# More constant products at the start, row-sum copies behind the key stage, and the first column sums ahead of a key turn

**Profiler page.** How to read it: one execution, slowest core, us unless ns; L and a number is a source line. 1 busy time by engine, 2 the same in 40 slices (tenths; PEclk the granted TensorE clock), 3 DMA queues, 4 the chain that set the end, 5 groups by cost and what they waited for, 6 DMA issues and landing times.

```text
span 612.7 us, 10420 instructions
## 1 busy us (share of the span) xinstructions
PE 586.7 (96%) x2991; PEld 283.6 (46%) x2992; DVE 450.8 (74%) x1072; ACT 401.8 (66%) x1116; POOL 276.0 (45%) x218
## 2 busy tenths in 40 slices
PE   7999999999999999999799999989999999999996
PEld 5554444444444444443254455444545444446542
DVE  4888885566678787888798999879998454647522
ACT  4889244554555587878999999979998244544100
POOL 0390013344430156555988888868787000002442
PEclk8999999999999999999999999999999999999999
DMA  8922102443321099887899999999999676441211
GB/s 297 418 82 69 70 0 87 171 172 145 134 98 70 9 192 227 176 226 120 170 181 197 184 188 180 190 210 178 188 181 186 184 245 260 158 191 67 88 55 70
DMA packets 181086, 96.70 MB, mean 158 GB/s; under 512 B 170544, under 2 KB 171696, under 8 KB 177200
## 3 DMA queue, kind: packets, MB, share of 16 engines
q1 hardware_dynamic: 179504, 91.95, 61.7%
q0 software_dynamic: 960, 3.15, 1.6%
q10 hardware_dynamic: 576, 1.05, 0.6%
HBM read 52.08 MB, written 2.10 MB: 88 GB/s over the span
## 4 chain that ended last, share of the span: by engine, by line
PE 55%; DVE 15%; ACT 14%; issue 7%; DMA 6%; POOL 1%; SPq 0%; DVEq 0%; ACTq 0%; POOLq 0%
PE bank L1359 51%; ACT arena L787 4%; DMA arena<-arena 3%; ACT arena L782 2%; ACT bank L565 2%; DMA arena<-in_stream 2%; DMA arena<-in_ffn_scale 2%; PE bank L1591 1%; PE bank L1706 1%; DVE arena L1209 1%; DVE ln_st L864 1%; DVE arena L1048 1%; DVE arena L860 1%; DVE arena L1109 1%; DVE arena L1013 1%
## 5 line engine op out<-in xcount | busy, mean ns | idle before, releaser
L1359 PE MATMUL bank<-arena 128*128 128x512 f16 (+1 forms) x2436 | 540.2, 380 | 15.4 <-DMA arena<-arena 7.0
L1359 PEld LDWEIGHTS bank<-arena 128*128 128x128 f16 (+1 forms) x2436 | 236.3, 98 | 297.9 <-issue 14.5
L500 POOL TENSOR_TENSOR arena<-arena 128x512 f16<-128x512 f32 x128 | 149.0, 1164 | 35.9 <-ACT arena L782 30.7
L1209 DVE CUSTOM_DVE_ANT_0 arena<-bank,arena 128x512 f32<-128x512 f32 x128 | 87.8, 686 | 14.0 <-PE bank L1359 8.9
L787 ACT ACTIVATE arena<-arena,lift 128x512 f32<-128x512 f32 x128 | 91.5, 715 | 5.5 <-DVE lift L1212 3.8
L860 DVE SCALAR_TENSOR_TENSOR arena<-arena 128x512 f16<-128x512 f32 (+1 forms) x104 | 72.7, 749 | 29.2 <-ACT arena L545 28.7
L782 ACT ACTIVATE arena<-arena 128x512 f16<-128x512 f32 x128 | 78.7, 616 | 2.0 <-DMA arena<-arena 2.0
L545 ACT ACTIVATE arena<-arena 128x512 f16<-128x512 f32 (+1 forms) x100 | 55.8, 616 | 34.3 <-PE bank L1359 19.9
L490 POOL TENSOR_TENSOR arena<-arena 128x512 f16<-128x512 f32 x32 | 45.0, 1407 | 63.1 <-DVE arena L1128 63.1
L565 ACT ACTIVATE bank<-bank 128x128 f32<-128x128 f32 x192 | 50.4, 263 | 19.5 <-PE bank L1359 16.3
L470 POOL TENSOR_TENSOR arena<-arena 128x1024 f32<-128x1024 f32 x11 | 25.9, 2353 | 45.2 <-ACT arena L661 45.2
(11 more groups left out here) (155 smaller groups left out, 480.6 us busy)
## 6 DMA issues: line engine op xcount, KB each, us to landing
arena<-in_stream SPq DMA_DIRECT2D x28, 1024.0 KB, 5.0
arena<-in_ffn_scale SPq DMA_DIRECT2D x11, 768.0 KB, 4.7
arena<-in_ffn_int SPq DMA_DIRECT2D x11, 512.0 KB, 3.4
arena<-arena SPq DMA_TRANSPOSE x160, 3.4
arena<-in_nat SPq DMA_DIRECT2D x2, 1024.0 KB, 9.8
arena<-in_stream ACTq DMA_DIRECT2D x4, 256.0 KB, 5.6
arena<-in_x SPq DMA_DIRECT2D x1, 1024.0 KB, 7.4
x_rows<-arena SPq DMA_DIRECT2D x4, 256.0 KB, 2.0
```

The source lines that it names most:

```text
L500: nc.gpsimd.tensor_tensor(p_nat[u][:, S2:2 * S2], xn[:, (u + 2) % 4, :], p_nat[u][:, 0:S2], ALU.subtract).then_inc(p_lo, 1)
L1209: nc.vector.tensor_tensor_reduce(xn[:, (u + 2) % 4, :], bank[u % 4][:], mask[:, u % 2, :], -1.0, BIG, ALU.add, ALU.min, nmax[:, u % 4, 0:1 ...
L1359: mm = nc.tensor.matmul(out_ap, w, m, start=start and n == 0, stop=stop and n == 3 * len(pairs) - 1, skip_group_check=True)
```

**Timings so far.**

- median of three runs: 613.63 us (613.23 to 615.96)
- profiled execution, its own time: 614.45 us
- its span: 612.7 us
- TensorE busy: 586.7 us (96%)
- VectorE busy: 450.8 us (74%)
- ScalarE busy: 401.8 us (66%)
- GpSimd busy: 276.0 us (45%)
- mean granted TensorE clock: 0.997

**Task.**

```python
x = x + fake_quant(layernorm(x)) @ fake_quant(ctx)       # 8-bit levels, then a product
x = x + ffn(layernorm(x))                                # 4-bit weights, silu(a) * b, hidden 1376
x = x + cross_attention(layernorm(x), ctx)               # 32 heads, 8 key heads of 128, RMS norm on q and k
x = x + one_of_8_experts(layernorm(x))                   # the expert with the highest gate
```

**Modification.** It raises the first run of constant products from 54 to 80, and puts 2, 2 and 8 of them behind the first three quarters of the first key product, where 6 stood behind the third. It moves the four row-sum copies of ScalarE from the steps of the key stage's second half to behind the last four key tiles, one behind each. It issues the column sums of the first half of the context ahead of key turn 14 and not behind it.

```diff
             for i in range(8):
                 k_step(1, i)
                 v_cut_piece(i)
-                if i in (1, 2, 3, 5):
-                    sum_row([1, 2, 3, 5].index(i))
             for i in range(4, 8):
                 k_tail(1, i, i % 2)
+                sum_row(i - 4)
...
                     pe.wait_ge(ones_set, 1)
-                    warm_up(54)
+                    warm_up(80)
                     pe.wait_ge(first_lo, 1)
...
-                        if n == 0 and c == C - 2:
-                            warm_up(6)
+                        if n == 0 and c < C - 1:
+                            warm_up([2, 2, 8][c])
...
             turn_q1(0)
             turn_q1(1)
+            sum_columns(0)
             norm_turn(14, 2)
-            sum_columns(0)
             sum_columns(1)
             norm_turn(15, 3)
```

**Estimate beforehand.** TensorE was taken to bound the stretch; start 1.1, copies 0.7 and column sums 0.6 us sum to 2.4 us, counted as 2.3 us at the end of 613.6. Forecast 611.3 us, range 609.3 to 613.3.

**Effect.** New time over old: 0.9966, so close to no change.

The median of 22 runs is 610.57 us after the change and 612.64 us before (22 runs as well, the three known ahead of the prediction among them). The ratio is 0.9966, with a 95% interval of 0.9958 to 0.9973: 2.1 us (0.34%) faster.

| | before | after |
|---|---|---|
| profiled execution, its own time | 614.45 us | 611.56 us |
| its span | 612.7 us | 609.8 us |
| TensorE busy | 586.7 us | 589.3 us |
| mean granted TensorE clock | 0.997 | 0.995 |

What follows compares the result with a forecast made beforehand.

Steps and rivals of the forecast that it cites:

- What bounds the stage: Start through key stage: TensorE bounds it, so earlier starts, a higher clock or lost idle gaps there reach the end.
- The start, 1.1 us: Before and in the first product: more constant products hold the clock; 1.55 us less 0.3 and 0.15, so 1.1 us.
- The copies, 0.7 us: Late key stage: moving ScalarE's copies removes TensorE's 1.12 us gap, part returns before the next turn; 0.7 us net.
- The column sums, 0.6 us: Key stage's second gap, 1.32 us, waiting for VectorE: first column sums of about 0.85 us fill it; 0.6 us gained.
- The sum: Whole kernel: 1.1 + 0.7 + 0.6 = 2.4 us, counted as 2.3 us at the end.
- the bad case: Start and last key tile: clock still falls and a sum copy delays the tile, giving 614.6 us; no chance given.
- the two prices: Added constant products at half clock on the path, 0.6 us; a sum copy delaying the last key tile, 0.7 us.

**Why the prediction was right in its sum and wrong in its terms.**

The prediction was 2.3 us faster (611.3 us, counted from a median of three runs of 613.6 us); the measured gain is 2.1 us (610.57 against 612.64 us, ratio 0.9966, 0.9958 to 0.9973). The main cause of the gain is that the two moves on ScalarE and TensorE close two waits of TensorE at the end of the key stage. Made without the new constants, they gave 0.9964 (0.9953 to 0.9976), all of the gain. The constants made alone gave 1.0005 (0.9992 to 1.0018), nothing.

- **What bounds the stage: right.** It said that TensorE bounds the stretch and that a gain made there is kept. In the trace, TensorE's second value product starts 2.82 us earlier, and so does its next turn of tokens, 20 us on (at 88.96 us before and 86.14 after). With two statistics of VectorE put behind its context cuts, on top of the whole change, the key stage ended 1.23 us later and the kernel became about 1.1 us slower (ratio 0.9984 and not 0.9966, with intervals that just touch).
- **The start, 1.1 us: this step failed.** It said that the clock would hold, which was right in all three traces with 80 constants, and that 1.1 us of it would reach the end. Measured alone it gave nothing (ratio 1.0005, 0.9992 to 1.0018), at most 0.5 us. It had the overlap wrong. The fifth key product needs the second context half, whose lo parts VectorE finished at 20.90 us before and 20.26 after. TensorE finishes its fourth product 1.5 us earlier and then waits 0.84 us, so the first key turn gains only 0.66 us. Of these, 0.28 us come from inputs that landed earlier in that execution and not from the change. The profile of before showed no wait there, because the slow first product hid it: 0.1 us was all that separated the last lo part (20.90) from the product (about 21.0).

  It also took the fall of the clock for the rule, and it is one case of two: with 54 constants the clock fell in two of four traces. Where it held, TensorE waited ahead of the fifth product as well (0.81 and 1.08 us), so more constants gain nothing. Where it fell, VectorE's lo parts came 0.35 to 0.73 us later, counted from its fourth lo part of the first operands, and no more than that can be won ahead of the first key turn. That these two together make the median's zero is argued from single traces; how often the clock falls over all runs was not measured. Both moves with 40 constants, so that the clock fell, gave 0.9974 instead of 0.9964, but those 0.6 us lie outside the profiled span (the spans have the same median, 608.8 us) and are no price of the clock.

  The 26 constants also took 2.26 us and not 1.4 us (7.27 less 5.01), since TensorE came to its full pace later in that execution (13 of them between 5 and 6 us, against 20 before); that cost nothing here, as they ended with the first operands.
- **The copies, 0.7 us: too small.** It said that the four copies on ScalarE hold up TensorE ahead of key turn 12 and that a part of that gap comes back ahead of turn 13. The first half was right: with the copies moved, the gap of 1.12 us is gone. But nothing came back ahead of turn 13, as VectorE's chain moved forward together with TensorE. Moving the copies alone gave 0.9980 (0.9966 to 0.9994), 1.2 us, an interval that holds 0.7 us too. In the trace it is 1.03 us against one in which the clock held as well; the gap itself was 0.89 and 0.90 us in the two such traces without this move, and 1.12 us in that of before, where the clock had fallen. That they cost nothing in their new place held: the last ends at 65.55 us, and the first reader of the sums starts at 66.31.
- **The column sums, 0.6 us: about right, a little small.** It said that they fill a wait ahead of key turn 14. Moved alone they gave 0.9987 (0.9976 to 0.9998), 0.8 us; the gap ahead of turn 14 fell from 1.32 to 0.46 us, which is 0.86 us.
- **The sum** came out by luck: a term 1.1 us too large met two that were together about 0.6 to 0.9 us too small (both moves: 1.90 us in the trace of the whole change against that of the constants alone, 2.2 us by the ratio with both moves made alone, 1.3 us predicted). The time of 614.6 us that it gave for the bad case does not follow from the two prices it named: 0.6 and 0.7 us on top of 613.6 give 614.9 us with no gain at all. Neither of the two came: the clock held, and the gap ahead of key turn 14 is 0.46 us with the copies moved and without.

The profiled executions differ by 2.9 us, more than the medians. By their timelines, 2.82 us arise before the value tiles end, 1.0 us more in the FFN, and 0.9 us are lost again in attention. The FFN's part appears also with the column sums alone (108.07 us for that stage, against 109.07 before), and attention took 181.6 to 183.1 us in eight traces without order, so neither belongs to the change. Of the 2.82 us, 0.66 us stand ahead of the first key turn, where the fall of the clock and the later inputs of that one execution of before count, and 0.26 us of the rest go with the clock too (43.72 us from there to the second value product before, 43.46 us with the constants alone). The other 1.90 us are the two moves.

**What to carry to other kernels.**

A gap that a slow engine hides is not in the profile: before a speed-up at the start is counted, look up when the next operands land, product by product, and take the smaller of the two gains. Work that only fills another engine's slack belongs where that engine waits anyway: four copies of 0.6 us between the squares cost 1.0 to 1.2 us, and nothing between the late key tiles. Where a state of the clock decides a term, one trace shows one case of it, and the effect of a part is read against a trace in the same state. A longer time is not yet a longer kernel: compare the spans before a cause inside the kernel is named.

**What the runs showed of the hardware.**

The clock after a gap is not a fixed function of the gap: it held behind 2.72 us of idle time (granted clock 1.00 from 8 to 12 us) and fell behind 2.32 us (0.50 from 9 to 12 us), both with 54 constants ahead. The 54 constants themselves took 4.65, 5.01, 5.21 and 5.73 us in four traces. The Trainium skill ("TensorE: Matmul & The Clock Gate", Part 1, What's actually happening) says that the number of slow products at a kernel's start varies from run to run; these four durations agree.

In the FFN, 0.2 us in the landing of a transfer became a microsecond on VectorE. Its two unpacking instructions wait for the scales, and GpSimd multiplies right behind. The timeline of all engines before the change, where VectorE comes first by 0.4 us but only with its first instruction:

```profile
131.20 1.97 DVE L1048 TENSOR_SCALAR arena<-arena,shift 128x512 int32<-128x512 int32 x2 [0.41 <-DMA arena<-in_ffn_scale]
131.62 1.27 POOL L465 TENSOR_TENSOR arena<-arena 128x512 f32<-128x512 f32 x1 [3.96 <-ACT arena L666]
```

And after it, where the second instruction has begun as well when GpSimd comes:

```profile
128.15 0.89 DVE L1047 TENSOR_SCALAR arena<-arena,shift 128x512 int32<-128x512 int32 x2 [0.18 <-DMA arena<-in_ffn_scale]
128.80 1.36 POOL L465 TENSOR_TENSOR arena<-arena 128x512 f32<-128x512 f32 x1 [3.96 <-ACT arena L665]
```

The pair of VectorE takes 1.97 us against 0.89 (its second instruction is on record from 131.60 to 133.17 us, where the median of its kind is 0.48 us), while GpSimd's own instruction hardly changes (1.27 and 1.36 us): VectorE pays when GpSimd starts while the first of the two still runs. In the trace of before it happened twice (at 131 and 148 us), and TensorE later waited for VectorE 0.34 us (ahead of 154.14) and 0.32 us (ahead of 194.13), which it did not after the change. The Trainium skill ("SBUF — State Buffer", SBUF: two separate sides) says that GpSimd and VectorE, where VectorE works in a two-port mode or reads two inputs in SBUF, share a pair of ports under an exclusive lock, held for a whole instruction; that these instructions of VectorE use the pair is an assumption here. By that rule the second instruction would be held until GpSimd ends at 132.89 us, and the trace agrees (it ends at 133.17). In the other order the rule would hold GpSimd until about 129.04 us and let it end near 130.3; it ends at 130.16, so the hold there is less than whole. That this made the FFN stage 1.0 us longer is read from traces and was not tried by itself: both traces with about 109.07 us (before, and the constants alone) show such a long pair twice, but single ones stand also in four of the six traces with about 108.07 us.
